# Where ScalarE takes the edge-weight exponentials of chunks 1 and 2 in a graph-attention and experts stage

### What does this kernel compute?

```python
src = concat(edge_index[0], loops); dst = concat(edge_index[1], loops)   # 262144 random edges
e = leaky_relu(a_src[src] + a_dst[dst], negative_slope=0.2)
ee = exp(e - segment_max(e, dst)[dst])                  # softmax over the edges into each node
alpha = ee / (segment_sum(ee, dst)[dst] + 1e-16)
agg = segment_sum(h[src] * alpha[:, :, None], dst) + b_gat
scores = layernorm(agg).reshape(M, HEADS, NUM_EXPERTS).mean(1)
w, topk_i = softmax(top_k(scores, 2))
for ei in range(4):
    hh = gelu(x @ W1[ei] + b1[ei])                      # 64 -> 128
    out += gate[ei] * (hh @ W2[ei] + b2[ei])            # 128 -> 64
h = layernorm(h + out)
```

### What was edited?

The exponential of chunk 0 stays where it was. The one of chunk 1 moves ahead of group 2's outputs, that of chunk 2 stands right behind it, and both are out of group 3. All other instructions keep their order on all engines; the diff shifts the line numbers behind it by two.

```diff
--- before.py
+++ after.py
@@ -2192,10 +2192,13 @@
             hidden(g, 0)
             if g >= 1:
                 keep_tokens(4 * g - 1)
-            if g >= 2:
-                weights(last, g - 2)
+            if g == NG - 2:
+                weights(last, 0)
             for e in range(1, EXP1):
                 hidden(g, e)
+            if g == NG - 2:
+                weights(last, 1)
+                weights(last, 2)
             if g == 0:
                 act.wait_ge(merged_s, 1)
             for i in range(4 * g, 4 * g + 4):
@@ -2203,7 +2206,6 @@
                 if i > 4 * g:
                     keep_tokens(i - 1)
         keep_tokens(4 * NG - 1)
-        weights(last, NCH - 1)
         rescale(last, 0)
         gate(0)
         scaled_experts(0, 0)
```

### Where does the old version spend its time?

The page is one execution under the profiler, slowest core; times in us unless marked ns, Lnnn a source line. Parts: engine busy times, 40 slices in busy tenths (PEclk is TensorE's granted clock), DMA queues, the critical chain, the costliest instruction groups (busy, mean ns, idle before and its releaser), DMA issues.

```text
span 845.4 us, 10423 instructions
## 1 busy us (share of the span) xinstructions
PE 439.8 (52%) x3409; PEld 309.3 (37%) x3409; DVE 601.5 (71%) x2087; ACT 272.7 (32%) x591; POOL 192.8 (23%) x202
## 2 busy tenths in 40 slices
PE   5996575776393659968778834740110141620000
PEld 5874575755382126556677332210000010200000
DVE  4999999967699999887798686999600130351387
ACT  2598677257102222223100333300000310620155
POOL 0100000000000000002000017777777772017500
PEclk9999787795586889997878955655555555665555
DMA  9100000010000000001000000000000131010002
GB/s 202 35 2 1 2 2 1 2 29 2 3 2 0 1 0 3 1 1 33 1 1 1 1 20 9 11 10 10 9 10 10 10 46 4 4 73 10 8 0 50
DMA packets 26681, 13.11 MB, mean 16 GB/s; under 512 B 21161, under 2 KB 25833, under 8 KB 26353
## 3 DMA queue, kind: packets, MB, share of 16 engines
q1 hardware_dynamic: 17696, 9.04, 4.2%
q0 software_dynamic: 6016, 2.32, 3.2%
q10 hardware_dynamic: 2904, 0.98, 0.7%
HBM read 8.43 MB, written 3.90 MB: 15 GB/s over the span
## 4 chain that ended last, share of the span: by engine, by line
issue 13%; DVE 13%; PE 12%; another core or an unknown queue 10%; ACT 3%; POOL 2%; DMA 1%; DVEq 0%; ACTq 0%; POOLq 0%
PE bank L2079 3%; DVE state_x L1780 2%; PE bank L1542 2%; POOL node_rows L2062 2%; PE bank L2089 2%; PE bank L1562 1%; DVE state_x L1777 1%; ACT masked_scores L2128 1%; PE bank L1625 1%; PE bank L2096 1%; PE bank L1614 1%; PE bank L1602 1%; DVE v_sums_and_norms L2433 1%; PE bank L310 1%
## 5 line engine op out<-in xcount | busy, mean ns | idle before, releaser
L2051 POOL DMA_INDIRECT gathered<-node_table,list_src_i x156 | 154.3, 989 | 152.3 <-issue 152.3
L437 ACT ACTIVATE dst_one_hot<-dst_lo,sign_edges 128x256 bf16<-128x256 bf16 x224 | 90.7, 511 | 16.8 <-PE bank L496 16.8
L496 PE MATMUL bank<-dst_one_hot 128*128 128x128 bf16 x1024 | 72.8, 245 | 38.1 <-DVE dst_one_hot L566 38.1
L496 PEld LDWEIGHTS bank<-dst_one_hot 128*128 128x128 bf16 x1024 | 71.5, 112 | 39.5 <-DVE dst_one_hot L566 39.2
L2341 DVE TENSOR_TENSOR segment_rows<-gathered,edge_weight_and_decay 128x1024 f32<-128x1024 f32 x3 | 3.7, 1225 | 103.1 <-issue 67.0
L566 DVE TENSOR_SCALAR dst_one_hot<-dst_hi 128x256 bf16<-128x256 bf16 x512 | 76.0, 356 | 0.3 <-ACT edge_keys_then_tokens L421 0.3
L2079 PE MATMUL bank<-h_features,e_w 64*128 64x512 f32 x64 | 42.5, 1060 | 59.3 <-issue 48.8
L2096 PE MATMUL bank<-ident,v_sums_and_norms 128*128 128x128 f32 x64 | 13.3, 342 | 87.6 <-issue 49.3
L2096 PEld LDWEIGHTS bank<-ident,v_sums_and_norms 128*128 128x128 f32 x64 | 8.6, 172 | 103.9 <-issue 52.9
L2079 PEld LDWEIGHTS bank<-h_features,e_w 64*128 64x128 f32 x64 | 14.9, 299 | 81.6 <-issue 62.3
L2062 POOL DMA_INDIRECT node_rows<-segment_table,segment_end_i x32 | 30.6, 956 | 62.1 <-DMA segment_table<-segment_rows 52.6
(11 more groups left out here) (452 smaller groups left out, 1067.8 us busy)
## 6 DMA issues: line engine op xcount, KB each, us to landing
gathered<-node_table,list_src_i POOLq DMA_INDIRECT x156
segment_table<-segment_rows SPq DMA_DIRECT2D x3, 768.0 KB
dst_one_hot<-in_L_ffn_edge_index SPq DMA_DIRECT2D x2, 1024.0 KB, 6.8
out_dram<-edge_keys_then_tokens SPq DMA_DIRECT2D x4, 256.0 KB, 2.9
images_then_col_weights<-in_x SPq DMA_DIRECT2D x2, 441.0 KB
images_then_col_weights<-in_x ACTq DMA_DIRECT2D x2, 441.0 KB
e_w<-in_L_ffn_W SPq DMA_DIRECT2D x6, 128.0 KB, 3.9
node_rows<-segment_table,segment_end_i POOLq DMA_INDIRECT x32
```

Of the source, the lines that this page charges most:

```text
L437: ins = act.activation(hot[q % 2][:, :, 64 + HOTS + k, :], x, ACT.Sign, bias=edge[:, k:k + 1])
L496: ins = pe.matmul(G.bank[0][:, 0:P], hot[u][:, b, 0:64, i:i + PAIR], hot[u][:, b, 64:P, i:i + PAIR], start=False, stop=True, skip_group_ch ...
L2051: pool.indirect_dma_start(Gt[:, j, :], None, A["table"], bass.IndirectOffsetOnAxis(ap=G.src_i[:, j:j + 1], axis=0)).then_inc(gat[g // per_ ...
```

### What were the times without the change?

| what | value |
|---|---|
| time before, median of 3 runs | 847.26 us (842.64 to 850.65) |
| the profiled execution's own time | 847.34 us |
| its span in the profile | 845.4 us |
| busy share: PE, DVE, ACT, POOL | 52%, 71%, 32%, 23% of the span |
| gather transfers of POOL, line 2051 | 156, 154.3 us busy, 152.3 us between them |
| node row transfers of POOL, line 2062 | 32, 30.6 us busy |
| idle time of DVE before line 2341 | 103.1 us in 3 waits |

### What happened to the run time?

The kernel now needs 2.9% less time.

The changed kernel takes 820.26 us (median of 4 runs, 817.17 to 827.08) where the kernel before takes 844.95 us on the same chip (4 runs, 842.63 to 850.65): a ratio of 0.971, 95% interval 0.963 to 0.979. The forecast was 829.3 us, in a range of 815 to 841. The profiled execution took 820.18 us, with a span of 818.2 us. In some of the experiments single executions fell into a state of the chip in which the whole kernel is slower; they are in no comparison of times.

A forecast was written before the change was run, and what follows sets the result against it. The prediction took the kernel to be held by slow signal passing while GpSimd sends many small transfers. From 847.34 us it took 15.6 (chunk 1) and 2.4 (chunk 2), giving 829.3 us, range 815 to 841.

The forecast's parts named there:

- Step 1: Chunk 1's exponential on ScalarE: no cost from its new place; VectorE starts line 2341 at 700.8 instead of 731.77.
- Step 2: Chunk 1's 21 VectorE instructions, mostly at 1.36 us each: chunk 2 begins at 723.4, 15.6 us earlier.
- Rival A: Quick signals for chunk 1's 21 VectorE instructions: first node row at 726.6, time 816; chance 0.13.
- Step 3: VectorE's wait for chunk 2's exponential: 0.7 us instead of 3.11, 2.4 us earlier; the way to the node rows stays.
- Step 4: Group 2's outputs and group 3, moved behind chunk 2's exponential: 20.2 us of work, covered by 14 us of slack.
- Step 5: The rest, from the first node row to the end: the same 87.45 us as before.
- Rival C: Moved expert work meets slow signals beside the node row transfers, `rescale` comes at 800: time 853.6; chance 0.07.
- Rival B: Slow cadence for all 21 of chunk 1's VectorE instructions: chunk 2 only 9.6 us earlier, time 835.3; chance 0.09.
- Its neighbour: Group 3's last steps meet slow signals at 11.2 us each, `rescale` some 8 us late: 837; chance 0.08.
- D: ScalarE reaches the wait late, or VectorE's exponents of chunk 1 come later: time stays at 845 to 849; chance 0.03.

The follow-up runs named there:

- second profile: The changed kernel, unchanged, profiled once more: 823.7 us.
- the probe with signals: Forty tiny VectorE instructions, each signalling and waiting for the one before, added ahead of chunk 0's exponents in the changed kernel: 831.81 us.
- no experts: The changed kernel with the four experts' two layers left out on TensorE and ScalarE: one execution 802.94 us, three others 820.64 to 823.61.

### Why was the prediction right, and 9 us off?

**Step 1, chunk 1's exponential costs nothing: right, but at another time.** ScalarE stood at the wait 44.40 us, and VectorE goes on 0.75 us behind its exponents (1.7 in the second profile; forecast 2.1). The start of line 2343 was to be near 701 us and was 678.51 (683.25 in the second): the exponents themselves, taken as fixed at 698.74, were done at 677.76.

**Step 2, 21 instructions at 1.36 us set chunk 2's start: the pace is real, but it did not bind there.** The step says that they "would begin behind a stretch that already ran at 1.36 us an instruction, with no rest". That came from one execution, in which chunk 0's exponential was late. In the first profile of the changed kernel it was 61 us earlier, VectorE rested 54.47 us ahead of chunk 1, and what ended its time ahead of chunk 2 was not its pace but the last gather. Chunk 2 began at 712.11, 26.9 us earlier than before where the step had 15.6. In the second profile, with the exponential at 655.73, chunk 1 met the pace but early enough to be through at 701.79; the gathers still set chunk 2's start but for 1.9 us, and the pace cost its time in chunk 2's exponents. Only the probe with signals shows the step as it was written, 19.9 us for the 21, and its first node row is at 741.61 where the forecast had 740.0. So 829.3 us is the time of a state that the changed kernel was not seen in: its five executions on record took 817.17 to 827.08. Rival A, with the first node row at 726.6 and the time at 816, chunk 2 waiting for the last gathers, was nearer to the measured median: 3.9 us in the node row (730.47), 4 us in the time. Its lengthened gathers are there too, 3.11 us at 682.17. That the result lies in the stated range is in part luck: the range was drawn to hold A, to which the prediction gave a chance of 0.13, and what bound the start of chunk 2 was A's gathers.

**Why chunk 0's exponential moves.** It stands behind group 1's outputs. In the first profile of the changed kernel ScalarE had the first of them at 543.91 us, before the slow stretch; in the profile of before it stood in the Gelus until 558.92 and had the first at 592.52, with seven still to come. From the first of them seven slow steps lead to the exponential: in both profiles of before, in the second of the changed kernel and in the two with one exponential moved it came 79.6 to 80.4 us behind it, with the first output anywhere from 567.00 to 592.52. Behind the output of 543.91 it came after 67 us. The code is the same up to that exponential, and the second profile of the changed kernel, with the first output at 576.13, shows that the same program can do either. So where TensorE and ScalarE have got to at some 544 us seems to decide over 45 to 60 us at the exponential; this is read from the traces, no edit tested it. The kernel before hides it, since its own stall at group 2's outputs ends at 721 in any case. Why executions of one program differ by these few us was not settled.

**Step 3: right in its wait**, 0.75 us, and the exponents 712.11 to 717.70 took 5.6 us (4.8 + 0.7 forecast). But the way from line 2343 to the first node row took 12.8 us instead of 11.05, since some scans met a slow step, so of the 2.4 us only 0.6 came through. In the second profile the exponents took 13.0 us, which the step had as quick.

**Step 4, the moved work fits into the slack: right.** It ran from 717.58 to 745.09, 27.5 us instead of 20.2, and ended 14.6 us behind the first node row (forecast 9); its last two copies waited 1.97 and 2.23 us. `rescale` came 754.25 - 730.47 = 23.8 us behind the first node row (forecast 23.7), with 7.85 us of idle time left.

**Step 5: right**, 87.7 us. The sum as it turned out is 847.34 - 27.5 + 0.3 = 820.1.

**Rival C** did not happen in the changed kernel, and its price was too high: it had the slow stretch end 16 us behind the last node row. With all three exponentials early it ended some 5 us behind it (769 to 775), and the damage was 18 us, not the 24 that lie between 829.3 and 853.6. **Rival B** lost to the rest ahead of chunk 1. Its neighbour, `rescale` late by 8 us for 837 us, was seen with chunk 0's exponential early: 9 us late, for 0.4 us. **D**: the exponents of chunk 1 were not later.

### What carries over to other kernels?

A stall may stand between two releases that the same chain needs: here each exponential moved alone gives nothing that can be measured, and both give 24.7 us, so an edit that "does nothing" should be tried with its partner. Before a forecast takes an arrival time from a profile, ask whether the kernel before would show it if it varied; behind a later stall a spread of 60 us is invisible, and one more trace would have shown part of it. What is put behind the critical signal has to end before the next burst of small transfers has lasted long: here work that ended 15 us behind the burst's start cost nothing, at 32 us it cost 0.4 us, and at 53 us it cost 18.

### What did the runs show of the hardware?

In the slow stretches, which begin some time after GpSimd's gathers do, VectorE's instructions get through at one in about 1.4 us behind a first 15 (with signals) or 20 (without). It holds for instructions of 128x1 as for scans of 128x64. It does not hold from the first gather on: in the profile of before the gathers begin at 503.84, and 37 instructions of VectorE run from 505.30 to 516.92 us, 0.31 us each. TensorE's steps fit the same number, if its weight loads count: an output step is 4 matmuls and 4 loads and takes 11.2 us, 8 x 1.4; a Gelu's is 2 and 2 and takes 5.6 us. VectorE's pace is 1.4 us with TensorE stepping beside it (the first probe) and with nothing on TensorE (no experts), so the two don't share it. That this first allowance refills with rest is argued from chunk 1 (10.7 us for 21 instructions behind 54 us of rest, 18.5 behind 8) and from the four quick steps behind 66 us; at what rate, the runs do not say. Nor do they say whether the pace belongs to the kernel or to its recording, as every execution here was recorded. "NOTIFIC — the notification-queue block" of the Trainium skill, section 7.1, has a recording pipeline that holds back its producers. A pace for instructions without signals agrees with that and doesn't show it.
